# Converting the expert weights to bf16: two slots on one queue, or four slots on two queues

## The diff under test

The transcode's buffer has four slots of 1536 columns instead of two of 1408. Loads stay on GpSimd's queue, which no longer waits for them; the sync queue waits for each load and issues the store. The weights are cut otherwise: each of the 128 partitions takes one contiguous 1/128 of the whole array, in pieces of up to 1536 columns, so there are 235 + 118 = 353 jobs in place of 256 + 176 = 432. The rotary stage's three temporaries now lie in `cbuf` and `rbuf`, which makes room. Where two semaphores of stores were waited for, four are.

```diff
-    wtb = es_wtb.enter_context(nc.sbuf_tensor("wtb", [128, 2, 1408], BF16,
+    wtb = es_wtb.enter_context(nc.sbuf_tensor("wtb", [128, 4, 1536], BF16,
                                               side="right"))
...
     w12f = d["w12i"].rearrange("e c m h -> (e c) (m h)").rearrange(
-        "(k p) q -> k p q", p=128)
+        "(p q) r -> p (q r)", p=128)
...
     tc_jobs = []
-    for k in range(64):
-        for j in range(4):
-            tc_jobs.append((w12f[k, :, j * 1408:(j + 1) * 1408],
-                            w12bf[k, :, j * 1408:(j + 1) * 1408], 1408))
-    for k in range(176):
-        tc_jobs.append((w3f[k, :, :], w3bf[k, :, :], 1024))
+    for (fsrc, fdst, total) in ((w12f, w12bf, 64 * 5632), (w3f, w3bf, 176 * 1024)):
+        off = 0
+        while off < total:
+            wdt = min(1536, total - off)
+            tc_jobs.append((fsrc[:, off:off + wdt], fdst[:, off:off + wdt], wdt))
+            off += wdt
...
-            par = i % 2
+            slot = i % 4
             srcf, dstb, width = tc_jobs[i]
-            S.slot_wait("gpsimd", ("wtb_st", par))
-            ml = S.dma("gpsimd", wtb[:, par, 0:width], srcf, f"tl{par}")
-            S.wait("gpsimd", f"tl{par}", ml)
-            ms = S.dma("gpsimd", dstb, wtb[:, par, 0:width], f"tw{par}")
-            S.slot_set(("wtb_st", par), f"tw{par}", ms)
+            S.slot_wait("gpsimd", ("wtb_st", slot))
+            ml = S.dma("gpsimd", wtb[:, slot, 0:width], srcf, f"tl{slot}")
+            S.wait("sync", f"tl{slot}", ml)
+            ms = S.dma("sync", dstb, wtb[:, slot, 0:width], f"tw{slot}")
+            S.slot_set(("wtb_st", slot), f"tw{slot}", ms)
...
+        qtmp = cbuf[:, 0:512]
+        t1b = rbuf[:, 0:512]
+        t2b = rbuf[:, 512:1024]
...
-    S.wait("sync", "tw0", S.cnt.get("tw0", 0))
-    S.wait("sync", "tw1", S.cnt.get("tw1", 0))
+    for _s in ("tw0", "tw1", "tw2", "tw3"):
+        S.wait("sync", _s, S.cnt.get(_s, 0))
```

More of the change, by code:

```diff
@@ L157, in build @@
                   "rl0", "rl1", "ru0", "ru1", "gr0", "gr1", "yd0", "yd1",
-                  "tl0", "tl1", "tw0", "tw1"):
[1 row of a table added]
         sems[sname] = es_all.enter_context(nc.semaphore(sname))
@@ L201, in build @@
     wstage = es_1.enter_context(nc.sbuf_tensor("wstage", [128, 2, NCT, 128], BF16))
-    qtmp = es_1.enter_context(nc.sbuf_tensor("qtmp", [128, 512], F32, side="right"))
-    t1b = es_1.enter_context(nc.sbuf_tensor("t1b", [128, 512], F32, side="right"))
-    t2b = es_1.enter_context(nc.sbuf_tensor("t2b", [128, 512], F32, side="right"))
     S.dma("sync", costab[:], d["cos"], "sd")
@@ L208, in build, with _flat @@
     m_tabs = S.cnt["sd"]
+    def _flat(ap, per_p):
+        return ap.rearrange("a b c -> (a b c)").rearrange("(p q) -> p q", p=128)
     w12f = d["w12i"].rearrange("e c m h -> (e c) (m h)").rearrange(
-        "(k p) q -> k p q", p=128)
+        "(p q) r -> p (q r)", p=128)
     w12bf = d["w12b"].rearrange("e c m h -> (e c) (m h)").rearrange(
-        "(k p) q -> k p q", p=128)
+        "(p q) r -> p (q r)", p=128)
     w3f = d["w3p"].rearrange("e h c -> (e h) c").rearrange(
-        "(k p) q -> k p q", p=128)
+        "(p q) r -> p (q r)", p=128)
     w3bf = d["w3b"].rearrange("e h c -> (e h) c").rearrange(
-        "(k p) q -> k p q", p=128)
+        "(p q) r -> p (q r)", p=128)
     tc_jobs = []
-    for k in range(64):
-        for j in range(4):
-            tc_jobs.append((w12f[k, :, j * 1408:(j + 1) * 1408],
-                            w12bf[k, :, j * 1408:(j + 1) * 1408], 1408))
-    for k in range(176):
-        tc_jobs.append((w3f[k, :, :], w3bf[k, :, :], 1024))
+    for (fsrc, fdst, total) in ((w12f, w12bf, 64 * 5632), (w3f, w3bf, 176 * 1024)):
[4 more added lines that the diff above has]
+            off += wdt
     tc_state = {"i": 0}
@@ L641, in build @@
     first_ffn_dma = [True]
[L642 to L645, removed]
+    for _q in ("sync", "gpsimd"):
+        for _s in ("tw0", "tw1", "tw2", "tw3"):
+            S.wait(_q, _s, S.cnt.get(_s, 0))
     S.wait("sync", "sp", m_pe_a3)
```

## The program it belongs to

```python
x = _layernorm(x + attn(x, Wq_down, ..., Wc))
x = _layernorm(x + ffn(x, Wg, W1, W2, W3))

def _L0_ffn_ref(x, Wg, W1, W2, W3):
    ...
    gating = jax.nn.softmax(sparse_logits, axis=-1)
    h1 = jnp.einsum('bsd,ehd->bseh', x, W1)
    h2 = jnp.einsum('bsd,ehd->bseh', x, W2)
    hidden = jax.nn.silu(h1) * h2
    expert_out = jnp.einsum('bseh,edh->bsed', hidden, W3)
    return jnp.einsum('bsed,bse->bsd', expert_out, gating)
```

## Baseline

| | before |
|---|---|
| time, median of 2 runs | 8407.66 us (8384.04 to 8431.27) |
| profiled execution, its own time | 8394.4 us |
| span of the profiled execution | 8392.9 us |
| spans of the 8 cores | 8353.2 to 8392.9 us |
| TensorE matmul busy | 5300.7 us, 63% |
| VectorE busy | 1586.6 us, 19% |
| ScalarE busy | 862.9 us, 10% |
| last job's store issued | 3017.6 us |
| load of `wcb` begins | 3018.24 us |

### Its profile

One profiled execution on the slowest core, in us unless ns is written; L12 is line 12 of the kernel. 1 busy time (PEld: TensorE's weight loads), 2 busy tenths in 40 slices (PEclk: granted clock), 3 DMA queues, 4 the chain that ended last, 5 costly groups with the idle time before them and its releaser, 6 DMA issues.

```text
span 8392.9 us, 61155 instructions; the slowest of 8 cores (8353.2 to 8392.9 us)
## 1 busy us (share of the span) xinstructions
PE 5300.7 (63%) x20398; PEld 1971.1 (23%) x20398; DVE 1586.6 (19%) x2608; ACT 862.9 (10%) x1427; POOL 899.9 (11%) x1662
## 2 busy tenths in 40 slices
PE   5666666662000024877877877878877877778774
PEld 1221111110000011333333333333333333333331
DVE  3542222220000024111111111111111111111113
ACT  0003333331000000100100000000000000000000
POOL 1011111111222100000010010010010010000000
PEclk7665555555555566999999999999999999999997
DMA  4245555555454431433433433433333333333332
GB/s 74 38 85 112 108 109 108 110 113 107 98 99 97 97 74 35 119 109 109 119 106 109 118 107 109 118 106 111 116 108 113 114 112 113 113 113 114 110 112 97
DMA packets 923161, 868.30 MB, mean 103 GB/s; under 512 B 65504, under 2 KB 788448, under 8 KB 922608
## 3 DMA queue, kind: packets, MB, share of 16 engines
q0 software_dynamic: 183248, 474.27, 25.0%
q1 hardware_dynamic: 739616, 390.12, 16.1%
HBM read 866.32 MB, written 146.80 MB: 121 GB/s over the span
## 4 chain that ended last, share of the span: by engine, by line
DMA 53%; PE 30%; issue 8%; DVE 4%; POOL 3%; POOLq 0%; ACT 0%; DVEq 0%; SPq 0%; ACTq 0%
PE pf L817 30%; DMA wtb<-w12i 16%; DMA w12s<-w12b 16%; DMA w3s<-w3b 11%; DMA wtb<-w3p 9%; POOL w12b L817 2%; POOL w3b L817 1%; DVE rbuf L817 1%; DVE oac L817 1%; DVE qtmp L817 1%; DVE lnm L817 1%; DVE t2b L817 1%; DMA wstage<-wq 0%; DVE gBt L817 0%; DVE cbuf L817 0%
## 5 line engine op out<-in xcount | busy, mean ns | idle before, releaser
L817 PE MATMUL pf<-w3s,hiddenG 128*128 128x512 bf16 x5632 | 1372.6, 392 | 620.5 <-DMA w3s<-w3b 575.1
L817 PE MATMUL pf<-uA,w12s 128*128 128x512 bf16 x5632 | 1343.5, 382 | 383.4 <-DMA w12s<-w12b 322.5
L817 PE MATMUL pf<-x1te,w12s 128*128 128x512 bf16 x5632 | 1333.0, 380 | 0.0
L817 DVE TENSOR_TENSOR hiddenG<-s1b,pf 128x512 bf16<-128x512 bf16 x704 | 484.2, 688 | 2301.7 <-PE pf L817 2295.7
L817 ACT ACTIVATE s1b<-pf 128x512 bf16<-128x512 f32 x704 | 421.2, 598 | 4476.6 <-PE pf L817 4409.2
L817 PEld LDWEIGHTS pf<-w3s,hiddenG 128*128 128x128 bf16 x5632 | 523.3, 100 | 1480.1 <-issue 1000.9
L817 POOL DMA_DIRECT2D w3s<-w3b x704 | 378.7, 538 | 4572.9 <-PE pf L817 4455.3
L817 PEld LDWEIGHTS pf<-uA,w12s 128*128 128x128 bf16 x5632 | 516.2, 98 | 1178.4 <-issue 653.4
L817 PE MATMUL pf<-wcb,uA 128*128 128x512 bf16 x256 | 81.2, 487 | 1059.8 <-DMA wcb<-wc 1059.8
L817 PEld LDWEIGHTS pf<-x1te,w12s 128*128 128x128 bf16 x5632 | 552.3, 98 | 668.7 <-issue 7.6
L817 DVE TENSOR_TENSOR oac<-pf,oac 128x512 f32<-128x512 f32 x256 | 156.0, 682 | 1876.6 <-PE pf L817 1876.6
(11 more groups left out here) (93 smaller groups left out, 1936.0 us busy)
## 6 DMA issues: line engine op xcount, KB each, us to landing
w12s<-w12b SPq DMA_DIRECT2D x704, 512.0 KB, 4.0
w3s<-w3b POOLq DMA_DIRECT2D x704, 256.0 KB, 2.9
wtb<-w12i POOLq DMA_DIRECT2D x256, 352.0 KB, 5.5
w12b<-wtb POOLq DMA_DIRECT2D x256, 352.0 KB, 2.7
wtb<-w3p POOLq DMA_DIRECT2D x176, 256.0 KB, 4.2
w3b<-wtb POOLq DMA_DIRECT2D x176, 256.0 KB, 2.4
xres<-x SPq DMA_DIRECT2D x16, 512.0 KB, 3.4
out<-outb SPq DMA_DIRECT2D x16, 512.0 KB, 2.6
```

What stands on the lines that cost most here:

```text
L817: inst = getattr(engine, meth)(*a, **k)
```

## Expected

The prediction took conversion to be bound by load latency: 4.3 us jobs end it near 1960 us, nine attention blocks add 380, and 680 us leave the 8393 us span. It forecast 7720 us, 8 times in 10 between 7480 and 7960.

## Timing with the edit

Change in run time: -11.1%.

The ratio to the kernel before is 0.8886, 95% interval 0.8847 to 0.8925. The profiled execution took 7504.67 us (before: 8394.4), its span is 7503.1 us on core 4. The median of 11 runs is 7622.89 us (7464.55 to 7785.6), beside 8613.14 us (8384.04 to 8771.6) over 10 runs of the kernel before; in some runs of either kernel the cores of one die are slowed, which lifts the medians, and the ratio leaves those runs out.

What follows compares the result with a forecast made beforehand.

Steps and rivals of the forecast that it cites:

- The bound: Conversion of expert weights to bf16: bound by latency, not DMA capacity, with about one load under way at a time.
- the job at 4.3 us: Conversion: a 1536-column job takes 4.3 us, from 3.8 to 4.0 us at full share, allowing about 0.9 share and some loss.
- some loss to eight cores reading at once: Conversion jobs: an allowance within 4.3 us for eight cores reading memory twice as fast; no separate size given.
- not at 1960: Conversion's end: 309 jobs, 14 to a block, 22 blocks of 60 us from near 640 us, ending near 1960 us.
- about nine blocks, 380 us: Attention left after conversion ends: about nine blocks, 380 us, before the projection starts.
- the 2340 us forecast for the projection's start: Projection after attention: starts at about 2340 us instead of 3018, removing 680 us from the span of 8393 us.
- the lower end of the range: Whole kernel: 7480 us, from a job of 3.8 us with little lost to the coupling.
- the 5.3 us named for the upper end (7960): Whole kernel: 7960 us if a conversion job takes about 5.3 us.
- The tie to attention: Sync queue: each ytmp copy stands behind 14 stores, making a block 60 us against some 42 us of attention.
- How far conversion gets before attention: Conversion before attention: about 44 of 353 jobs done when attention begins near 640 us.
- The way to end slower: Conversion: far-apart rows or shared memory keep a job at 7.3 us, time about 8650 us; slower by over 2%: 0.04.
- The experts' stage: The stage filling the rest of the span: issues the same work and should keep its time.

## Review

### Why the prediction was right, and where its sum was off

**The main cause.** The kernel takes 11% less time because the weights' conversion to bf16 no longer waits for one load before it issues the next, and has up to four jobs in flight: the share of the DMA engines rose from 0.53 to 0.96, a job of 1536 columns took 3.85 us, and the conversion, which had ended 1041 us behind attention, now ends 314 us before it (1823.8 and 2138.1 us). The projection's weights are loaded at 2141 us instead of 3018. The same slots and queues with the old layout, 7325.3 us, have the whole gain; the new layout alone, still one load at a time, took a ratio of only 0.9645, with a job at 6.6 to 6.8 us and the engines half busy. With two slots instead of four a job took 4.88 us and the kernel 7872.98 us. The count that matters is of loads and stores together: the median times from issue to landing over the time between jobs (an estimate) give 1.2 transfers under way before, 1.8 with two slots, 3.3 with four slots on one queue and 3.7 after, at DMA shares of 0.52, 0.75, 0.95 and 0.96.

**The bound was read rightly.** The prediction called the conversion bound by latency, not by DMA capacity, which rested on half-busy DMA engines beside an idle TensorE. Two rows suffice for such a reading: the share of the engines (0.50 to 0.53), and who waited for what (GpSimd for its own loads, 1115.8 us in attention). Multiplying the share by the time of a job gave 3.8 to 4.0 us of DMA work for 1536 columns; the full engines deliver a job in 3.85 us on the profiled core.

The Trainium skill, "DMA: Bandwidth & Descriptors", section "Anatomy of one DMA — SWDGE (gpsimd) path", gives a DMA from GpSimd a fixed part of about 2.0 us beside the part that grows with its bytes. The runs here agree: one load at a time landed in 4.2 us for 1024 columns and 5.4 us for 1536, which leaves some 1.8 us that does not grow with the size (an estimate from loads of two layouts).

Overlap hides this part; wider jobs only pay it less often: a job of 1536 columns took 6.59 us one at a time and 3.85 us overlapped.

**The term that was mis-sized: the job at 4.3 us.** The prediction put the DMA work of a job at 3.8 to 4.0 us and allowed for a share of 0.9 and some loss to eight cores reading at once; the share alone makes 4.2 to 4.4 us of it, so the loss had hardly a price of its own. Neither came: the share was 0.96, and the DMA work in a job (3.85 x 0.96 = 3.7 us) was no more than before. The conversion therefore ended at 1824 us and not at 1960: 136 us. The second part of the miss is what remained of attention at that point, "about nine blocks, 380 us": it was 314 us, 66 us less. Nine copies were left, as forecast, but attention runs ahead of its copies by the two slots of `ytmp`, so only seven blocks were left to compute:

```profile
L820 SPq DMA_DIRECT2D uA<-ytmp x9: 461/462/547, 1824.2 to 2138.1; - x9
L820 DVE TENSOR_TENSOR ytmp<-pf,bsb x7: 682/683/684, 1860.4 to 2137.3; 64x512 bf16<-64x512 f32 x7
```

Together that is 202 us, nearly the difference between the 2340 us forecast for the projection's start and the 2141 us measured, and so between 7720 us and the 7503 us of the profile. The time lay at the lower end of the range: 7504.67 us is 25 us inside its bound of 7480, and the quickest run, 7464.55 us, lies just below it. The bounds were not worked out from the sum: a job of 3.8 us gives some 7565 us by it, and the 5.3 us named for the upper end (7960) some 8030 us.

**The tie to attention was right, and its price is shown.** The prediction held that copies of attention's output standing behind 14 stores on the sync queue would delay attention. They did: 14 jobs of 3.85 us are 54 us, against some 42 us for a block of attention, VectorE waited 151.7 us for the copies, and attention took 1485 us instead of 1336. How far conversion gets before attention was right too: 44 stores were out when attention's first copy went, as forecast. Of the 1041 us that the overlap took away behind attention, 161 us came back inside it (2138.1 against 1976.9 us for the last copy; some 12 us of it are a later first copy on the profiled core, 652.9 against 640.4 us). With 10 jobs a block instead of 14, and nothing else changed, that wait vanished, attention took 1336 us again, and the span was 7317.2 us, 186 us below that of the kernel after. The ratios to the kernel before, 0.8749 (0.8686 to 0.8813) and 0.8886 (0.8847 to 0.8925), are over several runs and put the price of the tie lower, at some 115 us (an estimate: their difference times 8393 us). With all the transcode on GpSimd's queue, the sync queue free for the copies, attention took 1336 us as well, with the DMA engines at 95%, and the span was 7316.2 us: full DMA engines did not slow attention, the tie did. So the second queue bought no speed that one queue did not have (3.96 us a job, engines at 95%), and it brought the tie.

The Trainium skill, "DMA: Bandwidth & Descriptors", section "Issuing engines are not separate DMA queues", says that DMAs started by different engines end up on the same 16 DMA engines, and that a second issuer saves only the time to issue. The two spans above agree: 7317.2 us with two issuers, 7316.2 us with one.

**The way to end slower did not come.** It was that the layout's far-apart rows, or memory shared by eight cores, keep a job at 7.3 us. With the engines full, four slots and two queues in both, the new layout took 2.51 ns a column and the old one 2.49.

The Trainium skill, "DMA: Bandwidth & Descriptors", section "Latency and other measured facts", reports that copies slow down when the rows of a tile lie apart by large powers of two. The rows of W1 and W2 lie 64 x 5632 x 4 = 1441792 bytes apart here, 11 times a power of two, so the page's case does not arise, and the time of a column shows no loss.

**The experts' stage kept its time**, as held: from the load of the projection's weights to the end 5374.7 us before and 5361.9 us after, at a granted clock of 0.97 in the experts' windows of both, against 0.50 (1.2 of 2.4 GHz) in attention of both.

### What to carry to other kernels

When an engine is idle behind a stream of DMAs and the share of the DMA engines is near one half, multiply the time of a job by the share: that is what a job could come down to here, and several jobs in flight got there; once they did, wider pieces and a second queue added nothing. Then look at what else stands in the queue that takes the new waits: a short copy that compute needs, behind a batch of stores, ties compute to the stream. Fewer DMAs between two such copies, or a queue of its own, was worth some 115 us here by the ratios, and 186 us between the two profiled spans.

### What the runs showed of the hardware that was not expected

- Full DMA engines on all eight cores did not slow attention's own instructions: its exponentials took 687 ns each after and 689 before, its score matmuls 604 ns in both (means of their groups in the window 840 to 1260 us of the profiled cores).
- The cores do not convert at the same pace: in the window 840 to 1260 us of the kernel after, cores 3 and 4 started 109 loads and cores 1 and 7 116, and the last copy of attention came between 2063.7 us (core 1) and 2141.2 us (core 5). With 10 jobs a block it came between 1954.8 and 1965.2 us on all eight. Why the cores differ was not tried.
